# A vision tower block: joint value products for the second attention's tail, idle TensorE products in the state-space stage, narrower weight transposes

### Which function is being tuned?

```python
h = tok(x)                       # 2x2 conv, single-head attention over 144 tokens
h = h + attn(layernorm(h))       # a diagonal complex recurrence along the tokens:
#   B_elems = x @ B_norm.T ; s_t = L_diag * s_(t-1) + B_elems_t ; y = (s @ C.T).real
h = h + ffn(layernorm(h))
# ffn, x being its input:
h = rmsnorm(x, ln1_w)
q, k, v = heads(h @ wq.T, 4), heads(h @ wk.T, 2), heads(h @ wv.T, 2)   # 16 wide
q, k = rope(q), rope(k); k, v = repeat(k, 2), repeat(v, 2)
att = softmax(causal(q @ k.T / 4)); x = x + (att @ v) @ wo.T
flat = rmsnorm(x, ln2_w); weights = top2(softmax(flat @ router_w.T))   # 8 experts
return x + sum(weights[e] * ((silu(flat @ w1[e].T) * (flat @ w3[e].T)) @ w2[e].T) for e in range(8))
```

### What was edited?

There are three edits. In the value product of `kind` 2, eight pairs of products with 32 output rows and 32 columns become two products over all 128 channels and 128 columns, the second from a new tile `va` that is zero below its 16 rows. The result holds every head's rows against every head's queries; the copy `on` picks the blocks that are wanted with one copy and four short ones, where one copy did before. ScalarE copies the transposed weights of `kind` 2 with one instruction in place of two. In the state-space stage TensorE does 12 products whose result nobody reads before the first quarter's output product, and 3 before each of the other three. The routing weights' tile is 40 columns wide in place of 72.

```diff
-        wtok = both("wtok", [TC, NT, 72])
+        wtok = both("wtok", [TC, NT, 40])
+        va = both("va", [128, PAIRS, 128])
-        on = [t[:, 2, 0:2 * S] for t in t4]
+        on = [t[:, 2, 0:2 * S].rearrange("q (r s) -> q r s", r=2) for t in t4]
...
             for st in range(2):
+                nc.gpsimd.memset(va[st][:, :, :], 0.0).then_inc(s_pk, 1)
...
# ScalarE, values_out and attn2_out
-                    A(vt[st][0:QB, PAIRS:, :].rearrange("q i e -> q (i e)"), PS[0:QB, 4 * st + 1, :],
-                      ACT.Copy).then_inc(s_v2e.sem, 1)
+                    A(va[st][0:QB, :, :].rearrange("q i e -> q (i e)"), PS[0:QB, 4 * st + 1, :], ACT.Copy).then_inc(s_v2e.sem, 1)
...
-                        A(pt[st][:, 0:QA], b[:, 0:QA], ACT.Copy)
-                        A(pt[st][0:QB, QA:2 * QA], b[0:QB, QA:2 * QA], ACT.Copy).then_inc(s_pt2.sem, 1)
+                        A(pt[st][:, 0:2 * QA], b[:, 0:2 * QA], ACT.Copy).then_inc(s_pt2.sem, 1)
...
# VectorE, attn2_values and residual
-                    V.tensor_copy(on[st], PS[:, 4 * st + 3, 0:2 * S]).then_inc(s_on.sem, 1)
+                    b = PS[:, 4 * st + 3]
+                    V.tensor_copy(on[st][:, :, 0:QA], b[:, 0:2 * QA].rearrange("q (r s) -> q r s", r=2))
+                    for j in range(2 * NKV):
+                        e, o = slice(HP * j, HP * j + HP), 2 * QA + 2 * QB * j
+                        last = V.tensor_copy(on[st][e, :, QA:S], b[e, o:o + 2 * QB].rearrange("q (r s) -> q r s", r=2))
+                    last.then_inc(s_on.sem, 1)
...
-                    V.tensor_tensor(h3[st][:, t], xl[st][:, t], PS[:, 4 * st + 3, 2 * S:3 * S], ALU.add).then_inc(s_h3.sem, 1)
+                    V.tensor_tensor(h3[st][:, t], xl[st][:, t], PS[:, 4 * st + 3, 0:S], ALU.add).then_inc(s_h3.sem, 1)
...
# TensorE, state-space stage
+                def idle_products(n):
+                    for _ in range(n):
+                        mm(bank(0, 1), avg, piece(xn, 0), start=True, stop=True)
+
+                pe.wait_ge(s_rm.sem, s_rm.half(r, 2, 0))
+                idle_products(12)
                 for h in range(4):
                     st, a = h // 2, h % 2
+                    if h:
+                        idle_products(3)
                     pe.wait_ge(s_rc.sem, s_rc.half(r, 2, h))
...
# TensorE, value2 and project2
-                    b = PS[:, 4 * st + 3, 0:2 * S].rearrange("q (r s) -> q r s", r=2)
+                    b = PS[:, 4 * st + 3]
...
-                    for p in range(2):
+                    if kind < 2:
                         for kv in range(NKV):
-                            e = slice(64 * p + HP * kv, 64 * p + HP * kv + HP)
-                            if kind == p:
-                                last = mm(b[e, :, 0:QA], vt[st][:, i, e], pt[st][:, 2 * QA * kv:2 * QA * (kv + 1)], start=True, stop=True)
-                            elif kind == 2:
-                                o = 2 * QB * (2 * p + kv)
-                                mm(b[e, :, QA:S], vt[st][:, i, e], pt[st][:, o:o + 2 * QB], start=True, stop=False)
-                                last = mm(b[e, :, QA:S], vt[st][0:QB, PAIRS + i, e], pt[st][0:QB, QA + o:QA + o + 2 * QB],
-                                          start=False, stop=True)
+                            e = slice(64 * kind + HP * kv, 64 * kind + HP * kv + HP)
+                            last = mm(b[e, 0:2 * QA], vt[st][:, i, e], pt[st][:, 2 * QA * kv:2 * QA * (kv + 1)], start=True, stop=True)
+                    else:
+                        o = b[:, 2 * QA:3 * QA]
+                        mm(o, vt[st][:, i, :], pt[st][:, 0:QA], start=True, stop=False)
+                        last = mm(o, va[st][:, i, :], pt[st][:, QA:2 * QA], start=False, stop=True)
...
-                        last = mm(PS[:, 4 * st + 3, 2 * S:3 * S], wt[:, k, :], on[st][:, j * S:(j + 1) * S], start=(j == 0),
-                                  stop=(j == 1))
+                        last = mm(PS[:, 4 * st + 3, 0:S], wt[:, k, :], on[st][:, j, :], start=(j == 0), stop=(j == 1))
...
# TensorE, weights_rows
-                            last = nc.tensor.transpose(PS[0:72, rows_bank(st, q), o:o + TC], wtok[st][:, (2 * q + c) * 2 + p, :],
+                            last = nc.tensor.transpose(PS[0:40, rows_bank(st, q), o:o + TC], wtok[st][:, (2 * q + c) * 2 + p, :],
```

More of the change, by code:

```diff
@@ L417, in _ @@
             for st in range(2):
+                nc.gpsimd.memset(va[st][:, :, :], 0.0).then_inc(s_pk, 1)
+            for st in range(2):
                 nc.gpsimd.memset(ot[st][:, :, :], 0.0).then_inc(s_out[st], 1)
@@ L530, in _ @@
             act.wait_ge(s_pset, 7)
+            act.wait_ge(s_pk, 4)
             nc.scalar.preload_act_table_set("natural_log_exp_and_others")
@@ L782, in _ @@
                                        op0=ALU.mult, op1=ALU.subtract).then_inc(s_dset, 1)
-            dve.wait_ge(s_pk, 2)
+            dve.wait_ge(s_pk, 4)
             for r in range(ROUNDS):
@@ L1091, in _ @@
             pe.wait_ge(s_pset, 7)
-            pe.wait_ge(s_pk, 2)
+            pe.wait_ge(s_pk, 4)
             pe.wait_ge(s_down, 16)
```

### What did one profiled run look like?

The page is one execution under the profiler, slowest core; times in us unless marked ns, Lnnn a source line. Parts: engine busy times, 40 slices in busy tenths (PEclk is TensorE's granted clock), DMA queues, the critical chain, the costliest instruction groups (busy, mean ns, idle before and its releaser), DMA issues.

```text
span 1026.5 us, 16538 instructions
## 1 busy us (share of the span) xinstructions
PE 893.8 (87%) x5662; PEld 627.2 (61%) x5662; DVE 750.7 (73%) x1600; ACT 523.2 (51%) x1662; POOL 222.4 (22%) x255
## 2 busy tenths in 40 slices
PE   3958899899995899899989489989998758998998
PEld 2635357777753545677766254667876535556886
DVE  7776655999668565589965866569995677557987
ACT  4723664544371466554457058654445525665444
POOL 8044101122105400122200630012220233002222
PEclk9978998999896889889998699989998969998999
DMA  5000000000100000000010000000000000000000
GB/s 177 2 1 0 1 1 1 2 1 13 36 2 0 1 1 1 1 1 2 13 35 2 0 1 1 2 1 1 3 12 12 2 0 1 1 1 0 2 12 12
DMA packets 11603, 9.13 MB, mean 9 GB/s; under 512 B 9856, under 2 KB 10112, under 8 KB 11520
## 3 DMA queue, kind: packets, MB, share of 16 engines
q1 hardware_dynamic: 11520, 8.08, 2.8%
HBM read 5.72 MB, written 2.36 MB: 8 GB/s over the span
## 4 chain that ended last, share of the span: by engine, by line
PE 72%; DVE 19%; ACT 5%; issue 2%; POOL 1%; DMA 0%; DVEq 0%
PE PS L1375 9%; PE PS L1362 5%; PE PS L1366 5%; PE PS L1367 4%; PE PS L1363 4%; PE PS L1236 4%; DVE km L854 4%; PE PS L1269 3%; PE PS L1251 3%; DVE km L885 3%; PE PS L1173 3%; PE PS L1282 2%; PE PS L1098 2%; PE PS L1129 2%; PE PS L1272 2%; PE PS L1273 2%
## 5 line engine op out<-in xcount | busy, mean ns | idle before, releaser
L700 ACT ACTIVATE sg<-PS 128x384 f32<-128x384 f32 x264 | 129.3, 491 | 167.7 <-PE PS L1363 162.8
L1037 DVE TENSOR_TENSOR tg<-sg,PS 128x384 f32<-128x384 f32 x264 | 143.4, 548 | 15.7 <-ACT sg L700 11.6
L492 POOL TENSOR_TENSOR km<-tg,km 128x384 f32<-128x384 f32 x88 | 89.1, 1012 | 287.1 <-DVE tg L1037 234.1
L1046 DVE TENSOR_TENSOR km<-tg,km 128x384 f32<-128x384 f32 x176 | 124.4, 707 | 9.3 <-ACT km L694 3.4
L1375 PE MATMUL PS<-km,w2t 128*64 128x192 f32 x1056 | 106.1, 337 | 2.5 <-DVE km L1046 2.5
L641 ACT ACTIVATE t<-PS,ex 128x128 f32<-128x128 f32 x256 | 89.5, 362 | 23.4 <-DVE ex L896 23.4
L1362 PE MATMUL PS<-xs,w1h 128*128 128x384 f32 x264 | 101.4, 384 | 0.0
L1366 PE MATMUL PS<-xs,w3h 128*128 128x384 f32 x264 | 94.9, 359 | 2.5 <-DVE tg L1037 2.5
L1367 PE MATMUL PS<-xs,w3l 128*128 128x384 f32 x264 | 90.9, 344 | 0.0
L1363 PE MATMUL PS<-xs,w1l 128*128 128x384 f32 x264 | 90.7, 344 | 0.0
L1375 PEld LDWEIGHTS PS<-km,w2t 128*64 128x64 f32 x1056 | 68.4, 137 | 31.9 <-issue 21.2
(11 more groups left out here) (199 smaller groups left out, 1952.6 us busy)
## 6 DMA issues: line engine op xcount, KB each, us to landing
img<-in_x_dram SPq DMA_DIRECT2D x8, 288.0 KB, 3.9
out_dram<-ot SPq DMA_DIRECT2D x16, 144.0 KB, 2.3
km<-in_up_dram SPq DMA_DIRECT2D x2, 704.0 KB, 8.2
wt<-in_small_dram SPq DMA_DIRECT2D x1, 704.0 KB, 6.8
cst<-in_consts_dram SPq DMA_DIRECT2D x1, 544.0 KB, 5.5
w2t<-in_down_dram SPq DMA_DIRECT2D x1, 352.0 KB, 8.9
km<-in_small_dram SPq DMA_DIRECT2D x1, 192.0 KB, 5.5
km<-in_experts_dram SPq DMA_DIRECT2D x1, 64.0 KB, 6.5
```

What stands on the lines that cost most here:

```text
L492: nc.gpsimd.tensor_tensor(hh[:, n % HH], tg[:, n % 3], wbs[:, c % 2], ALU.mult).then_inc(s_hp.sem, 1)
L700: A(sg[:, n % 2], PS[:, n % 2, 0:CW], ACT.Silu).then_inc(s_sg.sem, 1)
L1037: V.tensor_tensor(tg[:, n % 3], sg[:, n % 2], PS[:, 2 + n % 2, 0:CW], ALU.mult).then_inc(s_tg.sem, 1)
L1046: V.tensor_tensor(hh[:, n % HH], tg[:, n % 3], wbs[:, c % 2], ALU.mult).then_inc(s_hd.sem, 1)
```

### How long did it take before?

| | before |
|---|---|
| median of 3 runs | 1025.38 us (1025.01 to 1029.12) |
| profiled execution, its own time | 1028.25 us |
| its span | 1026.5 us |
| mean granted TensorE clock | 0.913 |
| PE busy | 893.8 us (87%) |
| DVE busy | 750.7 us (73%) |
| ACT busy | 523.2 us (51%) |
| POOL busy | 222.4 us (22%) |
| chain that ended last | PE 72%, DVE 19%, ACT 5% |

### What was expected?

VectorE and GpSimd were taken to set the state-space stage's pace, TensorE the second attention's. 1025.4 - 8 - 18 = 999 us; some loss in the clock and at the stage's ends made it 1001 us, range 990 to 1014.

### What happened to the run time?

New time over old: 0.9722, so faster.

| | before | changed |
|---|---|---|
| median | 1025.20 us (4 runs) | 995.12 us (994.65 to 998.70, 4 runs) |
| ratio to before | | 0.9722, 95% interval 0.9663 to 0.9782 |
| profiled execution, its own time | 1028.25 us | 998.70 us |
| its span | 1026.5 us | 996.9 us |
| mean granted clock | 0.913 | 0.962 |

A forecast was written before the change was run, and what follows sets the result against it.

The forecast's parts named there:

- The idle products keep the clock, for 8 us: State-space stage: the clock holds, gaining 1.0 us on the last four passes and 0.9 on the centring, 8 in four rounds.
- The twelve idle products have to bridge the first wait: State-space stage: 24 idle passes last until about 320.8 us, leaving 3.1 us before the first output products, so the clock holds.
- TensorE saves 0.9 us in each tail: Second attention: sixteen small passes (1.41 us) become four of 128 columns (0.49), about 0.9 us from each of 32 tails.
- VectorE's short copies cost about half of it, so that 0.55 to 0.6 us is left of each tail, 18 us in all: Second attention: VectorE's one copy (0.45 us) becomes five, about 1.0 us; 0.55 to 0.6 us gained per tail, 18 us.
- Less some loss in the clock: Whole kernel: some loss in the clock and at the ends of the stage takes the sum from 999 to 1001 us.

### Why the predicted total held, and which terms under it did not

The forecast was 1001 us (990 to 1014) from 1025.4; 995.1 us was measured, 0.9722 of before (0.9663 to 0.9782). Direction and total are right. The main causes, from the stage times of the two profiled executions, which differ by 29.6 us: 8.5 us come from TensorE's clock, held up by the idle products through the end of the state-space stage; about 10 us from the second attention's shorter tails (a tail is the value products of the last 16 queries of a pair of images, with their copies; there are 32); and about 11 us from falls of the clock that did not come, most of them in the second attention. The forecast had the first term right, the second nearly twice too large (18 us), and the third with the wrong sign (2 us of loss). The last two errors, 8 us too much and 13 too little, cancelled in part, so the total is right in part by luck.

**The idle products keep the clock, for 8 us: right.** The forecast halved the passes that follow the last recombination, which ran at 1.2 GHz. The time from VectorE's first turn to the query products fell from 121.7 to 113.2 us in four rounds, and the last two output passes and the centring's eight from 0.96 and 2.88 us to 0.48 and 1.94. With idle products in the first and third round only, that stretch took 28.3 us in those two and 30.3 and 31.5 in the others. The Trainium skill's page "TensorE: Matmul & The Clock Gate", section "HAM oscillation — how this bites in real kernels", says that a wait between groups of products, if it is long enough, lowers the clock, so that each next group starts cold. The trace before agrees: after a wait of 8.8 us the output products ran at 0.50, and they did in every round.

**The twelve idle products have to bridge the first wait: not needed.** Without them the clock did fall before the first output products, the threes between the quarters brought it back before the last ones, and the stretch took 114.0 us against 113.2. The whole kernel took 993.4 us (0.9671 of before, 0.9610 to 0.9732), no slower than the changed kernel. The products on the path stand behind the last quarter, and three idle ones between quarters are enough to have the full clock there.

**TensorE saves 0.9 us in each tail: right.** Sixteen passes took 1.41 us, the four wide ones 0.45.

**VectorE's short copies cost about half of it, so that 0.55 to 0.6 us is left of each tail, 18 us in all: the step that failed.** The forecast priced the five copies at 1.0 us and let part of them hide. They take 1.12 us from the start of the first to the end of the last, and nothing of the short ones is hidden: without them the second attention takes 57.1 us a round in place of 63.2, which is 0.76 us a tail for copies that last 0.78. What a tail gains at a full clock is the difference between 63.2 us and the 65.5 to 66.1 of the rounds with narrow tails whose mean clock was 0.97 or more, in four kernels: 2.2 to 2.9 us a round or 0.28 to 0.36 a tail, some 9 to 12 us in all in place of 18. The rounds at 1.00 throughout, 65.46 us narrow and 63.24 wide, give the lower end. The terms add up to it: 0.96 us less on TensorE and 0.67 more on VectorE (1.12 for 0.45) leave 0.29. The reason is in the order: the copies of a half stand on VectorE ahead of the next unit's softmax weights, and both these weights and that half's projection start only when the last copy has ended (382.28 and 382.30 us after 382.25). TensorE was the busy engine of the stage (54.7 of 58.0 us), but at the tail the last wait ends on VectorE. The forecast also took a short copy for 64 columns; it has 32. A copy of 32 columns took 184 ns on average and one of 256 took 422, so by a straight line through the two some 150 ns of each copy are fixed. The page "VectorE: DVE Perf Modes" of the Trainium skill, in its section on the TRN2 errata, gives a copy from PSUM to SBUF a fixed 120 cycles, and one more for each column, at 0.96 GHz; by that a copy of 32 columns is estimated at 158 ns. The 184 ns measured are 26 more, and decide; that most of a short copy is fixed agrees.

**"Less some loss in the clock": the other way round.** The second attention gained 19.1 us and not 18, since about 8 of them are falls of the clock that did not come: before, two in three of four rounds, some 9 and 23 us after the first score product. The time from the first centring (the first layernorm's first product) to the first turn gained 3.3 us in the same way (6.3 us in a round at a clock of 1.00, 7.9 to 8.9 at 0.70 to 0.79, with the same work); the routing lost 2.6.

The narrow tails have a part in the second of the two falls. It comes right behind the narrow passes of two tails. With the wide tails and no idle products, the first fall came at the same place in two rounds (0.59 from 113.8 to 118.0 us) and the second did not (1.00 from 127.5 to 131.5, where it was 0.54), and those rounds took 64.9 us against 63.9 for the other two. By that an estimate of the first fall is 1.0 us, and of the second 1.8, as the two together cost 2.8 (68.8 or 68.9 against 66.1): some 5 of the 11 us are then the wide tails' doing. But narrow tails alone bring no fall. With the idle products alone they ran at a full clock in all four rounds, up to the stage's last 6 us (65.7 to 65.8 us), and the whole kernel took 997.8 us (0.9738, 0.9663 to 0.9813), nearly as little as with both parts.

That idle products protect the stages behind them did not stand: with idle products in the first and third round only, the second attention took 67.1, 71.1, 65.9 and 65.5 us, shortest in a round without them. With only two more VectorE products in each round of the kernel before, 5.7 us of work in all, the second attention ran at 65.5 to 66.1 us in all four rounds of the traced execution, and the time was 1.0049 of before (1.0004 to 1.0094). That the first of the two falls depends on where the round lies in time, and not on its work, is the account that fits; it is argued and not shown, as each kernel has one trace and executions of one kernel differ too: the fastest twelve of 19 of the kernel before, on one chip, ranged from 1007.3 us at a mean clock of 0.932 to 1020.7 at 0.916. The section "What's actually happening" of "TensorE: Matmul & The Clock Gate" in the Trainium skill states that the window over which the monitor that sets the clock judges TensorE runs freely and does not start anew with a kernel. Falls at the same two points in three rounds of one execution, and at neither in the fourth, agree with that.

**The parts do not add up.** The tails alone gave 1006.1 us (0.9808, 0.9757 to 0.9859), the idle products alone 997.8, both 995.1. The second attention is 9.5 us shorter with both than with the idle products alone (253.5 against 263.0 us), but in the profiled executions the first attention, the way to the first turn and the routing are 6.2, 4.4 and 2.7 us longer, in work that is the same. What the tails bring on top of the idle products was therefore not measurable in the total.

**Open.** Whether the rest of the 11 us, some 6, belongs to the change or to where its rounds happen to lie. The only trace of the kernel before is of an execution of 1028.3 us, and others took as little as 1007.3, so a part of it may be that execution's. The four runs of the change had a mean clock of 0.961 or 0.962, and the 27 runs of before whose clock was recorded had at most 0.932, which speaks for a lasting difference; but most of it is the clock held in the state-space stage itself (0.50 from 319 to 339 us in the second round before; four such stretches out of 1026 us are, as an estimate, 0.04 of the 0.049 between the two traces). The narrower routing tile was not tried by itself; its transposes lie in the experts' stage, which moved by 0.8 of 275.1 us.

### What carries over to other kernels?

When an engine is busy 94% of a stage, price a cheaper form of its work with what it hands to the next engine: short copies there can be on the path whole, and their fixed cost decides. Where TensorE waits between products that end a chain, a few idle ones in those waits can be enough; a longer row of them ahead of the first brought next to nothing here. Compare stages at the same granted clock, and whole kernels over many runs, before crediting a difference to an edit: two edits of about 20 and 30 us alone gave 30 together.

### What was not expected of the hardware?

Falls of the clock came inside stretches in which TensorE was busy nearly all the time: from 370 to 380 us in the kernel before it was busy 10.00 of 10.00 us, from 380 to 384 us 4.00 of 4.00, and the clock there was 0.57. The last passes before the fall were narrow ones of 32 rows and 32 columns; with wide ones in their place, behind the same first fall, it stayed at 1.00. The same narrow work ran at 1.00 as well, in the third round and in all rounds of two other kernels (with the idle products alone, and with two more VectorE products a round). The fastest twelve of 19 executions of one kernel on one chip still differed by 13.4 us (1007.3 to 1020.7), with mean clocks from 0.932 down to 0.916.
